# Transposed scores in units of one head and one PSUM bank, stacks loaded by chunk, and another fixed order of the attention

## What was changed

T becomes a unit of one head and one bank (`TBANKS` = 4 banks used in turn), with one exponential each, so 640 T units and exponentials in a layer in place of 320. The stacks of group `g + 2` are loaded chunk by chunk: the queries of a chunk once the step that read them is through its T, the keys of a chunk once the last step that reads them is. The order of the steps changes from step 9 on, and the order of the turns is no longer planned by a small model but written out as a string of 1472 letters (S, T, V for PV, M for MT, Y for YT). The number of S, MT, PV and YT units stays: 640, 16, 160, 16 in a layer.

```diff
-PE_LAT, SEM_NS, DVE_NS, LOAD_NS = 160, 80, 70, 20000
-STEP_ORDER = [(g, Q) for g in range(NG) for Q in (range(NCH) if g % 2 == 0 else reversed(range(NCH)))]
-LEAD, LEAD_REST = 280, 4
+TBANKS = 4
+STEP_ORDER = [(0, 0), (0, 1), (0, 2), (0, 3), (1, 3), (1, 2), (1, 1), (1, 0),
+              (2, 2), (2, 3), (3, 3), (3, 2), (2, 1), (3, 1), (2, 0), (3, 0)]
+TURNS = (
+    "SSSSSSSSSSSSSSSSSSSSSMSSSSSSSSSSTSTTSTTSTSTSSTTSTSTSVSTTTTSSTSSVSSVVSSSSSSSSSSSSSSSSSSSSSSSSSSSS"
+    "SSSSSSSSSSSSSSSSSSSSSMSSSSSSYSSSTSTTTSTSTSTSTSTVTSTTTSSTVTTTMSTTSSTVSTSTTSVSTTSSTTSVSSSTTSTTSVSS"
...
+    "SSTSTTSVTSTSTSVTSTTSSVTSTSTTTVTTTVTTTVYTTTTVTTMTTTVTTSTSSTTSTSVSTTSTTVTVTTTVTTTSTVTTTTVTTYTTMVTT"
+    "TTTTTTVVVYTTTYTTTTTTVTTTTTTTVVVY"
+)
...
-    t_list = [(n, i, kt, hp) for n in range(n_steps) for i, kt in enumerate(kts[n]) for hp in range(2)]
+    t_list = [(n, i, kt, h) for n in range(len(steps)) for i, kt in enumerate(kts[n]) for h in range(HG)]
...
-        psT = ps[:, 0:4, :].rearrange("p (b h) q -> p b h q", b=2)
-        RING0, PV_BANK = 4, 7
+        psT = ps[:, 0:TBANKS, :]
+        RING0, PV_BANK = TBANKS, 7
...
-                for g in range(2, NG):
-                    sp.wait_ge(s.t_filled, L * T_N + LAST_T[g - 2] + 1)
-                    for c in range(NCH):
-                        load_stacks(g, c)
+                for n, (g, Q) in enumerate(STEPS):
+                    if g + 2 < NG:
+                        sp.wait_ge(s.t_filled, L * T_N + LAST_T[n] + 1)
+                        for c in range(NCH):
+                            if c == Q:
+                                load_queries(g + 2, c)
+                            if n == LAST_KEY_STEP[g, c]:
+                                load_keys(g + 2, c)
...
-                        nc.scalar.activation(probs[:, o.j % SLOTS, 2 * o.hp:2 * o.hp + 2, o.off:CH],
-                                             psT[:, o.k % 2, :, o.off:CH], ACT.Exp, scale=SCALE).then_inc(s.exp_done, 1)
+                        nc.scalar.activation(probs[:, o.j % SLOTS, o.h, o.off:CH],
+                                             psT[:, o.k % TBANKS, o.off:CH], ACT.Exp, scale=SCALE).then_inc(s.exp_done, 1)
...
-                        if o.k >= 2:
-                            pe.wait_ge(s.exp_done, L * T_N + o.k - 1)
-                        for h in range(2):
-                            hh = 2 * o.hp + h
-                            ins = column_tiles(
-                                psT[:, o.k % 2, h, o.off:CH],
-                                k_stack[0:KROWS, o.g % 2, o.kt // TPC, hh, o.kt % TPC * P:(o.kt % TPC + 1) * P],
-                                q_stack[0:KROWS, o.g % 2, o.Q, hh, o.off:CH])
+                        if o.k >= TBANKS:
+                            pe.wait_ge(s.exp_done, L * T_N + o.k - TBANKS + 1)
+                        ins = column_tiles(
+                            psT[:, o.k % TBANKS, o.off:CH],
+                            k_stack[0:KROWS, o.g % 2, o.kt // TPC, o.h, o.kt % TPC * P:(o.kt % TPC + 1) * P],
+                            q_stack[0:KROWS, o.g % 2, o.Q, o.h, o.off:CH])
                         ins.then_inc(s.t_filled, 1)
```

More of the change, by code:

```diff
@@ L73 @@
 SLOTS = 3
-PE_LAT, SEM_NS, DVE_NS, LOAD_NS = 160, 80, 70, 20000
-STEP_ORDER = [(g, Q) for g in range(NG) for Q in (range(NCH) if g % 2 == 0 else reversed(range(NCH)))]
-LEAD, LEAD_REST = 280, 4
+TBANKS = 4
[4 more added lines that the diff above has]
+    "SSSSSSSSSSSSSSSSSSSSSMSSSSSSYSSSTSTTTSTSTSTSTSTVTSTTTSSTVTTTMSTTSSTVSTSTTSVSTTSSTTSVSSSTTSTTSVSS"
+    "TTSVSSTSTSTTTSVSTSTTSVSSTTSTTVSTTSTTSTTSTVSTVSTTSTSSTVSSTSVSSTSTTSTTSTSTVSSTTSTVMSTSTSTSTTSTTSSV"
+    "SSVSSTSTTSTTSVSSTTSTTSTSVSTSTTSYTSTTVSTSTTTSVTTSTSTTSSVTSTSVTTSTTSSTSTVSTSTSTSTVSTSTSTTSVSTSTSVS"
+    "SSSVSSTTYTSTSTTSVSTSTSTTSTSTVSSTTTSTSTSVMSTSSVSSTSTTSVSSTTSTTSSTVSTSTTSTSVSTSTSTTSTVTSTSTTSTVTST"
+    "TSTSTSTVSTSTSTVTSTTSTSVTSTSTTTSSVSTTSSTTSVSTTSTTSSVSSVMSSSTSTVSSTTSSTTSTSVSTSSTTTSVSTSSTTSTSTTSV"
+    "SSTSTSTSTTSTSTVSSTTSTSTSVSTSTTSSTVSTTSYTTSVSTSTTTVMSTSTSTTVSTTSTSVTSTTSYTSTSVSSTSVSSTTSTTSVSTSST"
+    "TSTTSTSVSSTTTSSTTSVSTSTTSTSVSTSTTSTSVSTSTTTSSVSTSTTTSSVSTTSTTSVMTTSTSTSVTSTSTSVTTSTTSTSSVSSTTTST"
+    "SVMSTSTTSYTSVSSTTSVSSTTTSSYTSTVSSTTTTSVSTTSTTSTSVSTSTTSVTSTTTSVTSTTSTSVTTSTSTTSVSTSTTSVSTTSTTSTS"
+    "VSTSTSVSSSSVSSTTSTTSTSVSSTTSTTSTSTVSSTTSTTSVMSTSSTTSSVSSVSSSTTTYTSTTSTSTSTVSTSTTTSSTVTTSTSTSTTSV"
+    "TSTSTVSTTSTSTSVSSVSYSTSTTTSSTVSSTSTTSTTSVSTSTSTTTSSTVSSTTSTTSSTVSTSTSTTSSVTSTSTTSSVTSTSTTSVMSSVS"
+    "STSSVSSTSTTSTTSTSVSTSSTTTYTSTSTVTSTTTSSTVTTSTTSTSVTSSTTSSTVTSTSTTSVSTSTSTTSVSTSTSTTSSVSTSTSTTSVS"
+    "TSTSTTSVSTTSTMTSSSVSSTVSSTSTSTTSTSVSTSSTTTSTVSTSTTSSTTSVSTSTSTTSVTSTTSTSVSTSSTTTVTTSTTSSVTSTSTTS"
+    "VMTSTVSTSTTSSTTSTSVTSTTSTSVSSSTTTTYSVSTSTTSTSVSSTSTTTSVSTSSTTTSVSTSTTTSSVSTSTTSTVMSTTSTTSVTTTVTT"
+    "SSTSTTSVTSTSTSVTSTTSSVTSTSTTTVTTTVTTTVYTTTTVTTMTTTVTTSTSSTTSTSVSTTSTTVTVTTTVTTTSTVTTTTVTTYTTMVTT"
+    "TTTTTTVVVYTTTYTTTTTTVTTTTTTTVVVY"
+)
 Step = namedtuple("Step", "kind n g Q h r c kt off first last hp ring k j sel", defaults=(None,) * 14)
@@ L92, in plan_attention @@
     steps = STEP_ORDER
-    n_steps = len(steps)
     s_units = [(n, h, r, c) for n, (_, Q) in enumerate(steps) for h in range(HG) for r in range(TPC)
@@ L96, in plan_attention @@
     kts = [list(range(TPC * Q, TPC * Q + TPC)) + list(range(TPC * Q)) for _, Q in steps]
-    t_list = [(n, i, kt, hp) for n in range(n_steps) for i, kt in enumerate(kts[n]) for hp in range(2)]
[L98 to L101, removed]
-    order = []
-    pe = dve = act = pool = 0.0
@@ L104, in plan_attention @@
[L104 to L134, removed]
-            n, h, r, c = s_units[si]
[L136 to L140, removed]
@@ L141, in plan_attention @@
+    t_list = [(n, i, kt, h) for n in range(len(steps)) for i, kt in enumerate(kts[n]) for h in range(HG)]
+    pv_list = [(n, i, kt) for n in range(len(steps)) for i, kt in enumerate(kts[n])]
+    order = []
+    ring = si = mt = yt = ti = pi = sel = 0
+    for turn in TURNS:
+        if turn == "S":
+            n, h, r, c = s_units[si]
             si += 1
-            s_done += width // P
             last = si == len(s_units) or s_units[si][0] != n
-            order.append(Step("S", n, g, Q, h=h, r=r, c=c, last=last, ring=ring))
@@ L145, in plan_attention @@
[L145 to L157, removed]
-            mt += 1
[L159 to L165, removed]
+            order.append(Step("S", n, *steps[n], h=h, r=r, c=c, last=last, ring=ring))
+        elif turn == "M":
+            order.append(Step("MT", mt, *steps[mt], ring=ring))
+            mt += 1
+        elif turn == "Y":
+            order.append(Step("YT", yt, *steps[yt], ring=ring))
@@ L166, in plan_attention @@
             yt += 1
-        elif kind == "T":
-            n, i, kt, hp = t_list[ti]
-            g, Q = steps[n]
+        else:
+            n, i, kt, *h = t_list[ti] if turn == "T" else pv_list[pi]
+            Q = steps[n][1]
             diag = kt >= TPC * Q
             off = P * (kt - TPC * Q) if diag else 0
[L172 to L194, removed]
-            last = i == len(kts[n]) - 1
[L196 to L201, removed]
@@ new lines, in plan_attention @@
+            last = i == len(kts[n]) - 1
+            if turn == "T":
+                order.append(Step("T", n, *steps[n], kt=kt, off=off, h=h[0], k=ti, j=ti // HG, first=diag,
+                                  last=last and h[0] == HG - 1))
+                ti += 1
+            else:
+                sel += diag
+                order.append(Step("PV", n, *steps[n], kt=kt, off=off, first=i == 0, last=last, j=pi,
+                                  sel=sel if diag else None))
+                pi += 1
@@ L202, in plan_attention @@
+        ring += turn in "SMY"
+    assert (si, ti, pi) == (len(s_units), len(t_list), len(pv_list)) and mt == yt == len(steps)
     return steps, order
@@ L213, in build_program @@
     YT_RING = {o.n: o.ring for o in ORDER if o.kind == "YT"}
-    LAST_T = {o.g: o.k for o in ORDER if o.kind == "T"}
+    LAST_T = {o.n: o.k for o in ORDER if o.kind == "T"}
+    LAST_KEY_STEP = {(g, c): n for n, (g, Q) in enumerate(STEPS) for c in range(Q + 1)}
     with ExitStack() as ctx:
@@ L387, in _, with load_queries @@
             for L in range(2):
-                def load_stacks(g, c):
+                def load_queries(g, c):
                     h0 = g % 2 * HG
@@ L398, in load_stacks, with load_keys @@
                                      ).then_inc(stack_in[g % 2][c], 16)
+                def load_keys(g, c):
+                    h0 = g % 2 * HG
+                    for first, n in STACK_RUNS:
+                        rows_ = slice(first * DH, (first + n) * DH)
                         src = (D["k_parts0"][c, 0:n, :, g * HG:(g + 1) * HG, :] if L == 0 else
@@ L402, in load_stacks @@
                                      src.rearrange("s d h t -> s d (h t)")).then_inc(stack_in[g % 2][c], 16)
+                def load_stacks(g, c):
+                    load_queries(g, c)
+                    load_keys(g, c)
```

(4 more changed lines are left out.)

## What the kernel has to compute

```python
scores = jnp.einsum('bhqd,bhkd->bhqk', q_full, k_full) * scale
scores = jnp.where(causal[None, None], scores, -jnp.inf)
probs = jax.nn.softmax(scores, axis=-1)
y = jnp.einsum('bhqk,bhkd->bhqd', probs, v)
...
x = x + _layernorm(_L0_attn_ref(_layernorm(x), ...))
x = x + _layernorm(_L0_ffn_ref(_layernorm(x), ...))
x = x + _layernorm(_L1_attn_ref(_layernorm(x), ...))
x = x + _layernorm(_L1_ffn_ref(_layernorm(x), ...))
```

## The kernel as it stood

| | before |
|---|---|
| median of the timed runs | 1305.29 us |
| the profiled execution: own time, span | 1312.36 us, 1310.6 us |
| mean granted TensorE clock | 0.938 |
| PE, DVE, ACT, POOL busy | 1183.3, 1040.9, 721.0, 334.9 us |
| window 300 to 350 us: PE, DVE, ACT busy | 49.55, 47.60, 35.45 us |
| window 450 to 500 us: PE, DVE, ACT busy | 49.73, 34.91, 40.97 us |
| window 500 to 550 us: PE, DVE, ACT busy | 38.45, 20.78, 24.61 us |
| exponentials (L622) | 640, 542.0 us busy |
| masked maxima (L835), two instructions each | 512, 248.1 and 72.0 us busy |

### One profiled run, no edit

One profiled execution on the slowest core, in us unless ns is written; L12 is line 12 of the kernel. 1 busy time (PEld: TensorE's weight loads), 2 busy tenths in 40 slices (PEclk: granted clock), 3 DMA queues, 4 the chain that ended last, 5 costly groups with the idle time before them and its releaser, 6 DMA issues.

```text
span 1310.6 us, 35514 instructions
## 1 busy us (share of the span) xinstructions
PE 1183.3 (90%) x14872; PEld 557.0 (42%) x14872; DVE 1040.9 (79%) x2746; ACT 721.0 (55%) x919; POOL 334.9 (26%) x561
## 2 busy tenths in 40 slices
PE   5767999999999998799979789999999999987996
PEld 4432333433433433556645233333344333354664
DVE  6857898999999961778863778899899999438776
ACT  2442455777777787234342434477776777853332
POOL 2322101123310122334432211111322111314443
PEclk9976898999999999899999678899999999998999
DMA  5353000200200000000025310002002000000000
GB/s 168 117 151 107 15 2 3 82 20 4 80 21 2 3 3 2 1 33 1 1 74 186 94 60 2 2 18 84 4 20 83 3 3 2 3 1 1 10 24 33
DMA packets 31600, 49.95 MB, mean 38 GB/s; under 512 B 7245, under 2 KB 24143, under 8 KB 31431
## 3 DMA queue, kind: packets, MB, share of 16 engines
q1 hardware_dynamic: 25376, 41.95, 10.6%
q0 software_dynamic: 5488, 5.34, 1.4%
q10 hardware_dynamic: 576, 0.39, 0.1%
HBM read 32.56 MB, written 14.68 MB: 36 GB/s over the span
## 4 chain that ended last, share of the span: by engine, by line
PE 64%; DVE 19%; DMA 6%; issue 3%; POOL 3%; ACT 3%; SPq 1%; ACTq 0%; POOLq 0%; DVEq 0%
PE ps L940 62%; DVE m_tile L833 6%; DVE ps L835 3%; DMA k_parts<-parts 3%; DMA q_stack<-m_rows 2%; POOL q_stack L508 2%; DVE region_p L693 1%; DVE stats L680 1%; PE ps L1087 1%; ACT region_p L622 1%; DMA q_parts<-parts 1%; DVE region_p L891 1%; PE ps L935 1%; SPq L396 1%; SPq L401 1%
## 5 line engine op out<-in xcount | busy, mean ns | idle before, releaser
L622 ACT ACTIVATE region_p<-ps 128x1024 f32<-128x1024 f32 (+3 forms) x640 | 542.0, 895 | 284.2 <-PE ps L940 280.8
L833 DVE TENSOR_REDUCE m_tile<-ps 128x1 f32<-128x512 f32 x768 | 499.2, 684 | 50.6 <-PE ps L940 48.4
L940 PE MATMUL ps<-k_stack,q_stack 96*32 96x512 bf16 (+3 forms) x5120 | 412.1, 372 | 23.8 <-DVE v_all L741 7.6
L940 PE MATMUL ps<-q_stack,k_stack 99*32 99x512 bf16 (+3 forms) x5120 | 344.2, 360 | 14.6 <-DMA q_stack<-m_rows 10.8
L940 PE MATMUL ps<-region_p,v_all 128*17 128x512 f32 (+3 forms) x2560 | 291.0, 532 | 4.5 <-POOL region_p L513 4.5
L940 PEld LDWEIGHTS ps<-k_stack,q_stack 96*32 96x32 bf16 x5120 | 136.2, 97 | 336.3 <-DVE m_tile L833 152.5
L835 DVE CUSTOM_DVE_ANT_0 ps<-ps,causal 128x128 f32<-128x128 f32 (+3 forms) x512 | 248.1, 497 | 31.8 <-PE ps L940 30.1
L940 PEld LDWEIGHTS ps<-q_stack,k_stack 99*32 99x32 bf16 x5120 | 126.4, 98 | 134.2 <-ACT region_p L622 39.6
L513 POOL TENSOR_SCALAR_AFFINE_SELECT region_p<-region_p 128x512 f32<-128x512 f32 x128 | 81.1, 635 | 286.3 <-ACT region_p L622 284.0
L940 PE MATMUL ps<-region_a,w_ffn 128*128 128x512 f16 x512 | 124.1, 388 | 6.1 <-DVE region_a L725 5.2
L656 ACT ACTIVATE k_stack<-ps,cols 128x512 f32<-128x512 f32 x64 | 44.0, 687 | 128.2 <-PE ps L940 125.8
(11 more groups left out here) (93 smaller groups left out, 907.8 us busy)
## 6 DMA issues: line engine op xcount, KB each, us to landing
k_parts<-parts SPq DMA_DIRECT2D x16, 384.0 KB, 8.3
q_parts<-parts SPq DMA_DIRECT2D x16, 384.0 KB, 8.6
q_stack<-q_parts SPq DMA_DIRECT2D x32, 192.0 KB
k_stack<-k_parts SPq DMA_DIRECT2D x32, 192.0 KB
q_stack<-q_parts SPq DMA_DIRECT2D x32, 128.0 KB
k_stack<-k_parts SPq DMA_DIRECT2D x32, 128.0 KB
X<-in_x SPq DMA_DIRECT2D x4, 512.0 KB, 6.3
q_stack<-q_parts SPq DMA_DIRECT2D x32, 64.0 KB
```

Of the source, the lines that this page charges most:

```text
L622: nc.scalar.activation(probs[:, o.j % SLOTS, 2 * o.hp:2 * o.hp + 2, o.off:CH], psT[:, o.k % 2, :, o.off:CH], ACT.Exp, scale=SCALE).then_in ...
L833: nc.vector.tensor_reduce(maximum, scores, AX.X, ALU.max).then_inc(s.ring_free, 1)
L940: return pe.matmul(o, a, b, start=first, stop=last)
```

## A guess before measuring

The prediction took VectorE and TensorE to set the pace in the attention bulk and ScalarE the end of each stage. It summed 1305.3 + 8 (tail) - 19 (bulk) = 1294 us, range 1270 to 1319.

## Timing with the edit

New time over old: 0.9779, so faster.

| | before | after |
|---|---|---|
| median of the timed runs | 1305.37 us (4 runs) | 1276.57 us (4 runs, 1274.39 to 1279.47) |
| ratio, 95% interval | | 0.9779, 0.9759 to 0.9800 |
| the profiled execution: span | 1310.6 us | 1272.6 us |
| PE, DVE, ACT busy | 1183.3, 1040.9, 721.0 us | 1166.8, 1044.2, 755.1 us |

The kernel is 28.8 us faster.

A forecast was written before the change was run, and what follows sets the result against it.

The forecast's parts named there:

- What it can give back is in the bulk: Bulk of both attention stages: smaller units fit between score units, saving 3% of some 320 us per layer, 19 us in all.
- The tail costs 8 us more: End of each attention stage: ScalarE sets the end, exponentials cost 18% more, about 4 us more per layer, 8 in all.
- not 42: Bulk of the attention stages: split exponentials lift ScalarE from about 35 to about 42 of 50 us, still below VectorE.
- 79 heads against 84: Tail of each stage: head units left behind the twentieth last score unit, 79 in the new string against 84 before.
- The chunked loads free nothing that a stall in the chain of waits asks for.: Loads of stacks by chunk: no stall in the chain of waits needs them, so no gain was counted.
- The rival: Attention stages: fixed order stalls three engines, bulk loses 1% (6 us), tail costs 8 us: 1319 us; 0.31 for slower.

## Looking back

### Why the prediction was wrong

The prediction was 1294 us (1270 to 1319), 11 us faster; 28.8 us were measured. The direction was right, the mechanism was not: the gain that was forecast stood in the bulk of each attention stage, which gave nothing, and the real one stood at the start and at the end. The main cause of the outcome is the start of the new order. It lets score units run far ahead in the first steps, so that VectorE, which sets the pace there, idled 4.2 us in place of 13.3 us over the first 150 score units of layer 0. With the old start put back VectorE idled 12.7 us again and the kernel took 1295.1 us (ratio 0.9913 against 0.9779 of the whole change), so the start is worth some 18 of the 28.8 us. It is worth that with the rest of the new order behind it: the new start alone, put before the old rest, brought 8 us (1299.0 us, ratio 0.9936). The other some 11 us come from the rest of the new order, with single units and loads by chunk, mostly at the end of the stages. Single units and loads by chunk are conditions of the new order: with pairs put back into it the kernel took 1296.7 or 1302.8 us (ratios 0.9922 and 0.9966, by where the pair was placed), with the loads by group put back 1306.1 us (0.9994), and with single units alone in the old order 1304.6 us (0.9994).

**"What it can give back is in the bulk", 3% of 320 us in each layer, 19 us.** This step failed. The bulk gave nothing: from score unit 150 to 600 the kernels take 274.7 and 274.2 us in layer 0, and 274.7 and 274.1 us in layer 1. VectorE needs 0.61 us for a score unit in both. Its idle time in that stretch of layer 0 did fall, from 17.2 to 13.4 us, but its instructions, whose lengths add up to 311 us in both, overlapped less, so that it was busy 3.4 us longer: idle microseconds of a row are not a reserve. The gain stood in a stretch that the prediction never looked at, the first 100 us of each stage: 10.6 and 10.9 us. There the old order has 7 turns between the transpose of the maxima of step 2 and the first T that needs them; the new one has 36, and 31 against 7 in step 3. In step 1 it has 105 scores done before the first T, against 60. The trace before had shown it: chains from the last maxima over GpSimd and DMA to `q_stack` at 122, 157 and 198 us, 3.6 to 7 us each. TensorE filled them with its few score units and stood still for long only once (3.7 us at 126 us), but behind each one came mixed work at a granted clock of 0.65 to 0.74, with VectorE busy 7.5 to 7.6 of 10 us.

**The low clock.** It was not in the prediction, and it is hardly shortened by the change; it is moved. The granted clock of the whole stage, from the first score to the last exponential, before:

```profile
91.00:522.00 431.00, 410.78 (x6475) 161.07 (x6464) 365.76 (x958) 283.87 (x340) 88.96 (x193) 0.94 0.10 29
729.00:1161.00 432.00, 411.84 (x6473) 160.97 (x6466) 365.77 (x958) 284.71 (x340) 89.45 (x193) 0.94 0.09 26
```

and after:

```profile
87.00:501.00 414.00, 403.76 (x6476) 176.14 (x6476) 367.31 (x958) 300.82 (x660) 89.09 (x193) 0.94 0.12 30
707.00:1124.00 417.00, 406.39 (x6472) 172.57 (x6464) 367.66 (x958) 301.69 (x660) 89.38 (x193) 0.93 0.11 27
```

At 0.93 to 0.94 some 50 to 58 us of each stage are at the 1.2 GHz level in both kernels (an estimate from these rounded means). Before, part of them stood behind each stretch of scores alone, where TensorE has all kinds of work; after, most of them stand where it has only scores and VectorE is the slower one. The Trainium skill, TensorE: Matmul & The Clock Gate, section "What's actually happening", says that the throttled state is the default and that activity releases it. The trace agrees: 0.50 from 130 to 140 us, where only score units run, and 1.00 from 150 us, once the transposed scores join. In the trace before, one gap of VectorE of 4.1 us goes with the standing still at 126 us, and the other 9.2 us of its 13.3 us are short gaps, 5.4 us of them at the low clock. How much of the 10.6 us is the standing still, how much the clock and how much the work that piled up was not tried apart.

**The tail costs 8 us more, as ScalarE sets the end and a single exponential is 18% dearer for each head.** This failed in size and in sign. ScalarE did not set the end: with single units alone in the old order it was busy 2.4 us longer from the twentieth last score unit on (37.8 against 35.4 us), and the stretch took 42.7 us in place of 42.8. The price was taken from the length of one instruction (602 ns against 1022 ns for two heads). Instructions that follow each other overlap, so the price is busy time by count: 435.5 us for 448 pairs is 972 ns, 486 ns for a head; 460.6 us for 896 single ones is 514 ns. That is 6%, not 18%. Over the whole kernel it came to 34.6 us more of ScalarE (542.0 to 576.6 us), and ScalarE was busy 38.1 to 40.1 us of 50 from 250 to 400 us, not 42. And the heads were counted without their widths: 79 heads against 84 look like 6% less work, but by columns it is 13% less (31232 against 35840). The Trainium skill, Perfetto Trace Analysis, section "Optimizing Scalar/DVE Operations", says it: the overhead of an instruction shows about twice in the profiled length, as half of it overlaps the next one. The trace has the overlap, and a larger one than that half: a single exponential lasts 610 ns and takes 514, so 96 ns are hidden. By the Trainium skill's some 51 ns of busy overhead for ScalarE on PSUM, an estimate of the split's price is 51 ns for a pair of heads; the trace agrees roughly, with 2 x 514 - 972 = 56 ns. And the end got shorter, by 6.1 us in layer 0 and 2.8 us in layer 1 from score 600 on. With the old start put back, which leaves only the later part of the order changed, the last exponential of layer 0 still came 5.7 us earlier, 4.7 us of it behind score 600. The fewer columns that are left behind the scores go with it, but which trait of the new order does it (four short steps at the end, or its mix of turns) was not tried apart.

**"The chunked loads free nothing that a stall in the chain of waits asks for."** The old order has no long wait of TensorE for these loads in its trace, but this was the wrong question. The new order begins group 3 as its eleventh step, not its thirteenth, and with the loads by group TensorE stood 10.7 us for them at 346 us, and each layer lost some 13.7 us. The loads by chunk make the new order of steps possible; in the old order they were not tried.

**The rival, that the order stalls three nearly full engines in turn and loses 1% of the bulk.** It did not happen to the changed kernel, and ScalarE was never nearly full. A larger loss in the bulk came with pairs in the same order, with ScalarE at only 36 of 50 us: 283.0 and 284.9 us from score 150 to 600 in place of 274.2 us, 3 to 4%. The range of 1270 to 1319 us held the time; the expected gain was less than half of the measured one.

### What to carry to other kernels

Where an engine is the limit for most of a stage, look for the gain at the ends of the stage, where the order first fills the pipeline and last drains it: here a latency chain of 3.6 to 7 us recurred with each of the first steps, each time with little but scores to fill it and with mixed work at a low clock behind it, and one long lead of scores took 8 to 11 us off the start of each stage. Parts of a change to a fixed order are not terms of a sum: taking one out can lose all of it, and adding one alone can bring nothing, so price them together or test them both ways. Count what is left in a tail by its columns, not by its units. Price instructions that follow each other by busy time over count, not by the mean length of one.

### What the runs showed of the hardware

The time at the low clock was nearly the same in both kernels (a mean clock of 0.93 to 0.94 over stages of 414 to 432 us), though the new order has no wait of TensorE's matmuls over 1.4 us from 87 to 210 us; in a stretch of nothing but 4 score matmuls for each reduction the granted clock was 0.50 (130 to 140 us) with TensorE shown as busy 9.36 of 10 us. A low clock cost next to nothing where the engine that it feeds was the slower one: VectorE was busy 9.97 of those 10 us. Exponentials from PSUM lasted 610 ns for 512 columns, but took 514 ns each in busy time, so some 96 ns of each were hidden under its neighbours.
